# Second attention: the score products on the two halves of the array's rows

## What was changed

The query stack is stored once, without zeros, and a head's score products use only its own 64 rows: even heads the upper half, odd heads the lower. At each head TensorE alternates a rows product of head h with a columns product of head h^1, which lies in the other half. The parts of the maximum are stored in both halves, so that the `pick` product also takes 64 rows. Ahead of each head stands one identity product of 256 columns into the bank that the columns will write; at heads 0 and 8 three identity products of 512 columns stand ahead of the wait for the stacks. Both waits of a head now stand ahead of its first score product. VectorE copies a half of the query stacks in one instruction of 128 partitions in place of two of 64, and two fills of zeros at the start go.

```diff
--- before.py
+++ after.py
@@ -1187,8 +1187,8 @@
         stack_rows = [k[:].rearrange("p w h s e -> p (w h) s e") for k in stack]
 
         free = m.pool_a[:].rearrange("p t d -> p (t d)").bitcast(BF16)
-        Q_COLS, K_COLS = HEADS * SEQ, PAIRS * SEQ
-        qT = [free[:, p * Q_COLS:(p + 1) * Q_COLS].rearrange("p (j r t) -> p j r t", r=2, t=SEQ) for p in range(2)]
+        Q_COLS, K_COLS = PAIRS * SEQ, PAIRS * SEQ
+        qT = [free[:, p * Q_COLS:(p + 1) * Q_COLS].rearrange("p (j t) -> p j t", t=SEQ) for p in range(2)]
         kT = [free[:, 2 * Q_COLS + p * K_COLS:2 * Q_COLS + (p + 1) * K_COLS].rearrange("p (j t) -> p j t", t=SEQ) for p in range(2)]
         GROUPS, GROUP_ROWS, SLOTS = HEADS // 4, 32, 8
         scratch = m.scratch.rearrange("p t d -> p (t d)")
@@ -1262,7 +1262,7 @@
                     pe.wait_ge(xT_ok, b + 1)
                     wait(pe, n_ok, b)
                     wait(pe, v_ok, b)
-                    wait(pe, turned_v, times(pe, b, 4))
+                    wait(pe, turned_v, times(pe, b, 2))
                     wait(pe, turned_a, times(pe, b, 2))
                     for w in range(WIN):
                         k = pe.matmul(b_qkv[:, w, 0:3 * D], xT[:, w * P:(w + 1) * P], m.qkv[:], start=True, stop=True)
@@ -1274,7 +1274,7 @@
                         pe.wait_ge(k_part_ok, times(pe, b, 3) + 3)
                         pe.wait_ge(v_ok, b + 1)
                     else:
-                        pe.wait_ge(turned_v, times(pe, b, 4) + 2)
+                        pe.wait_ge(turned_v, times(pe, b, 2) + 1)
                         pe.wait_ge(turned_a, times(pe, b, 2) + 1)
                     for i in range(2):
                         out = b_stack[i].bitcast(BF16).rearrange("p (j w t) -> p j w t", j=4, w=WIN)
@@ -1285,15 +1285,17 @@
                                                  m.ident_b[:])
                         k.then_inc(stack_ps, 1)
 
-                def rows(b, p, b16, h):
+                def rows_may_start(b, b16, h):
+                    wait(pe, max_ok, b16 + (h - 1))
                     if h % 8 == 0:
-                        pe.wait_ge(turned_v, times(pe, b, 4) + (2 + h // 4))
+                        keep_busy(pe, m, b_rows[h % 2], 3)
+                        pe.wait_ge(turned_v, times(pe, b, 2) + (1 + h // 8))
                         pe.wait_ge(turned_a, times(pe, b, 2) + (1 + h // 8))
-                    wait(pe, max_ok, b16 + (h - 1))
-                    for w in range(WIN):
-                        k = pe.matmul(b_rows[h % 2][:, w * SEQ:(w + 1) * SEQ], qT[p][:, h // 2, h % 2, w * P:(w + 1) * P], kT[p][:, h // 2, :],
-                                      start=True, stop=True)
-                    k.then_inc(s_ps, 1)
+
+                def rows(p, h, w):
+                    r = slice(h % 2 * STACK, (h % 2 + 1) * STACK)
+                    return pe.matmul(b_rows[h % 2][:, w * SEQ:(w + 1) * SEQ], qT[p][r, h // 2, w * P:(w + 1) * P], kT[p][r, h // 2, :],
+                                     start=True, stop=True)
 
                 def turn_max(b, half):
                     pe.wait_ge(parts_ok, times(pe, b, 2) + (half + 1))
@@ -1307,17 +1309,21 @@
                         k = pe.transpose(b_maxT[:, w * P:(w + 1) * P], max_parts[:, half, w].rearrange("p r h -> p (r h)"), m.ident_b[:])
                     k.then_inc(maxT_ps, 1)
 
-                def columns(b, p, b16, h):
-                    if h % HALF == 0:
-                        pe.wait_ge(maxT_ok, times(pe, b, 2) + (1 + h // HALF))
-                    if h >= 2:
-                        pe.wait_ge(p_ok, b16 + (h - 1))
-                    out = b_cols[h % 2]
-                    for w in range(WIN):
-                        pe.matmul(out[:, w * SEQ:(w + 1) * SEQ], kT[p][:, h // 2, w * P:(w + 1) * P], qT[p][:, h // 2, h % 2, :],
-                                  start=(w == 0), stop=False, skip_group_check=True)
-                    pe.matmul(out.rearrange("p (w t) -> p w t", w=WIN), m.pick[:, h % HALF, :], across(maxT[:, h // HALF, :], WIN),
-                              start=False, stop=True, skip_group_check=True).then_inc(st_ps, 1)
+                def columns_may_start(b, b16, i):
+                    if i % HALF == 0:
+                        pe.wait_ge(maxT_ok, times(pe, b, 2) + (1 + i // HALF))
+                    if i >= 2:
+                        pe.wait_ge(p_ok, b16 + (i - 1))
+
+                def columns(p, h, w):
+                    r = slice(h % 2 * STACK, (h % 2 + 1) * STACK)
+                    pe.matmul(b_cols[h % 2][:, w * SEQ:(w + 1) * SEQ], kT[p][r, h // 2, w * P:(w + 1) * P], qT[p][r, h // 2, :],
+                              start=(w == 0), stop=False, skip_group_check=True)
+
+                def less_max(h):
+                    r = slice(h % 2 * STACK, (h % 2 + 1) * STACK)
+                    pe.matmul(b_cols[h % 2].rearrange("p (w t) -> p w t", w=WIN), m.pick[r, h % HALF, :],
+                              across(maxT[r, h // HALF, :], WIN), start=False, stop=True, skip_group_check=True).then_inc(st_ps, 1)
 
                 def weigh(b, p, g):
                     if g == 0:
@@ -1356,10 +1362,20 @@
                 def step(b, p, with_columns, with_rows, with_parts, with_x, with_out):
                     b16 = times(pe, b, HEADS)
                     for h in range(HEADS):
+                        if with_columns:
+                            columns_may_start(b, b16, h)
+                            pe.matmul(b_cols[(h ^ 1) % 2][:, 0:SEQ], m.ident_b[:], across(m.ident_b[:], 2), start=True, stop=True)
                         if with_rows:
-                            rows(b + 1, 1 - p, b16 + HEADS, h)
+                            rows_may_start(b + 1, b16 + HEADS, h)
+                        for w in range(WIN):
+                            if with_rows:
+                                k = rows(1 - p, h, w)
+                            if with_columns:
+                                columns(p, h ^ 1, w)
+                        if with_rows:
+                            k.then_inc(s_ps, 1)
                         if with_columns:
-                            columns(b, p, b16, h)
+                            less_max(h ^ 1)
 
                         if with_out and h == 0:
                             turn_sums(b - 1, GROUPS - 1)
@@ -1445,7 +1461,7 @@
                             act.wait_ge(st_ps, b16 + (h + 1))
                             if h % 4 == 0:
                                 wait(act, sums_ps, times(act, b, GROUPS) + (h // 4 - 1))
-                            act.activation(pT[:, h % SLOTS].rearrange("p w t -> p (w t)"), b_cols[h % 2], ACT.Exp).then_inc(p_ok, 1)
+                            act.activation(pT[:, (h ^ 1) % SLOTS].rearrange("p w t -> p (w t)"), b_cols[(h ^ 1) % 2], ACT.Exp).then_inc(p_ok, 1)
                             if h >= 4 and h % 4 == 1:
                                 keep_sums(b, h // 4 - 1)
                         if with_columns and h == 3:
@@ -1492,7 +1508,7 @@
                         if k % 2 == 0:
                             if k:
                                 g.sem_inc(gate_in, 1)
-                            g.tensor_copy(parts[:, :, k // 2, :], left).then_inc(parts_ok if k == MAX_STEPS else chain_m, 1)
+                            g.tensor_copy(parts[:, :, k // 2::8, :], left.unsqueeze(2).broadcast_to([P, WIN, 2, HALF])).then_inc(parts_ok if k == MAX_STEPS else chain_m, 1)
                         else:
                             g.tensor_tensor(rest[:], left, parts[:, :, k // 2, :], ALU.subtract).then_inc(chain_m, 1)
 
@@ -1589,8 +1605,6 @@
             @block.vector
             def _(v):
                 for p in range(2):
-                    v.memset(qT[p], 0.0)
-                for p in range(2):
                     v.memset(v1[:, p, :, :, HEAD1:GROUP_ROWS], 0.0).then_inc(set_ok, 1)
                 v.wait_ge(set_ok, 2)
                 for p in range(2):
@@ -1636,12 +1650,11 @@
                     src = normed[1][:].rearrange("p (h e) -> p h e", e=HEAD1)
                     v.tensor_tensor(src, src, stack_rows[1][:, :, part, :], ALU.subtract).then_inc(k_rest_ok, 1)
 
-                def keep_stack(b, p, half, r):
+                def keep_stack(b, p, half):
 
                     v.wait_ge(stack_ps, times(v, b, 4) + (2 * half + 1))
-                    own = slice(r * STACK, (r + 1) * STACK)
-                    v.tensor_copy(qT[p][own, 4 * half:4 * half + 4, r, :],
-                                  b_stack[0].bitcast(BF16)[own, :].rearrange("p (j t) -> p j t", t=SEQ)).then_inc(turned_v, 1)
+                    v.tensor_copy(qT[p][:, 4 * half:4 * half + 4, :],
+                                  b_stack[0].bitcast(BF16).rearrange("p (j t) -> p j t", t=SEQ)).then_inc(turned_v, 1)
 
                 def invert(b, g):
                     v.wait_ge(sumsT_ps, times(v, b, GROUPS) + (g + 1))
@@ -1688,11 +1701,9 @@
                         if with_out and h == 0:
```

(7 more changed lines are left out.)

## The program it belongs to

```python
qkv = (x @ qkv_w.T).reshape(B, N, 3, H, Dh)
q, k, v = (qkv[:, :, 0], qkv[:, :, 1], qkv[:, :, 2])
q = _rmsnorm(q, q_norm_w)
k = _rmsnorm(k, k_norm_w)
attn = jnp.einsum('bnhd,bmhd->bhnm', q * scale, k)
attn = jax.nn.softmax(attn, axis=-1)
out = jnp.einsum('bhnm,bmhd->bnhd', attn, v).reshape(B, N, C)
return out @ proj_w.T + proj_b
```

## Baseline

| what | value |
|---|---|
| measured time, median of 3 | 2484.46 us (2484.13 to 2486.15) |
| profiled execution, its time and its span | 2484.93 us, 2483.2 us |
| mean granted TensorE clock, whole program | 0.975 |
| second attention, 1570 to 2120 us: PE, DVE, ACT, POOL busy | 511.74, 466.47, 448.19, 318.83 us of 550 |
| granted TensorE clock there | 1.00 |
| maxima there (16 per sequence) | 383, so one sequence per 550 / (383 / 16) = 22.98 us |

### Its profile

The page is one execution under the profiler, slowest core; times in us unless marked ns, Lnnn a source line. Parts: engine busy times, 40 slices in busy tenths (PEclk is TensorE's granted clock), DMA queues, the critical chain, the costliest instruction groups (busy, mean ns, idle before and its releaser), DMA issues. The chain is left out here.

```text
span 2483.2 us, 58168 instructions
## 1 busy us (share of the span) xinstructions
PE 2258.4 (91%) x16993; PEld 1551.9 (62%) x16993; DVE 1903.2 (77%) x4318; ACT 1624.1 (65%) x4586; POOL 1185.8 (48%) x2156
## 2 busy tenths in 40 slices
PE   5999999999999999998979659999999999978886
PEld 3777777777777777776646435555555555536565
DVE  6777877777877777775645468888888888849996
ACT  6666666666666666663423248878888888846665
POOL 4444444344444444445701255555565565426665
PEclk9999999999999999998989869999999999999998
DMA  9100000000000000000122100000000000000000
GB/s 273 40 1 0 0 0 0 0 0 0 0 0 0 0 0 0 0 1 28 48 70 74 51 8 8 5 6 6 4 6 6 4 6 6 1 1 13 18 18 20
DMA packets 55757, 44.92 MB, mean 18 GB/s; under 512 B 6592, under 2 KB 48768, under 8 KB 55680
## 3 DMA queue, kind: packets, MB, share of 16 engines
q1 hardware_dynamic: 48176, 29.58, 4.1%
q0 software_dynamic: 6016, 13.64, 1.8%
q10 hardware_dynamic: 1488, 0.74, 0.1%
HBM read 24.02 MB, written 19.92 MB: 18 GB/s over the span
## 5 line engine op out<-in xcount | busy, mean ns | idle before, releaser
L501 POOL TENSOR_TENSOR a_probs<-a_probs,a_rden 128x256 f32<-128x256 f32 (+1 forms) x512 | 412.3, 826 | 610.5 <-DVE a_rden L588 610.5
L434 ACT ACTIVATE a_probs<-a_masked,a_nmax 128x128 f32<-128x128 f32 (+1 forms) x1024 | 451.7, 447 | 3.6 <-DVE a_nmax L582 0.6
L1685 DVE TENSOR_REDUCE q_nmax<-ps 128x2 f32<-128x512 f32 x512 | 346.2, 688 | 65.8 <-PE ps L1294 63.7
L577 DVE TENSOR_TENSOR a_masked<-ps,a_mask 128x768 f32<-128x768 f32 x256 | 245.2, 958 | 145.4 <-PE ps L295 143.8
L420 ACT ACTIVATE a_qkT<-ps 128x512 f32<-128x512 f32 x256 | 151.8, 593 | 312.9 <-PE ps L285 312.9
L1448 ACT ACTIVATE gate_up<-ps 128x512 f32<-128x512 f32 x512 | 297.2, 605 | 52.2 <-PE ps L1319 44.1
L582 DVE TENSOR_REDUCE a_nmax<-a_masked 128x2 f32<-128x256 f32 (+1 forms) x512 | 259.2, 548 | 8.9
L295 PE MATMUL ps<-a_qkT 64*128 64x128 f32 (+1 forms) x2048 | 237.8, 351 | 2.4 <-ACT a_qkT L420 0.3
L1294 PE MATMUL ps<-pool_a 128*128 128x256 bf16 x1024 | 199.7, 277 | 43.6 <-DVE q_nmax L1685 34.2
L305 PE MATMUL ps<-ident,a_probs 128*128 128x128 f32 x1536 | 209.7, 273 | 0.9 <-POOL a_probs L501 0.9
L305 PEld LDWEIGHTS ps<-ident,a_probs 128*128 128x128 f32 x1536 | 183.6, 141 | 27.2 <-POOL a_probs L501 1.9
(11 more groups left out here) (287 smaller groups left out, 4842.6 us busy)
## 6 DMA issues: line engine op xcount, KB each, us to landing
sorted_x<-pool_a SPq DMA_DIRECT2D x5, 1024.0 KB, 9.5
e_x<-sorted_x SPq DMA_DIRECT2D x80, 64.0 KB, 1.8
sorted_y<-e_y POOLq DMA_DIRECT2D x40, 128.0 KB, 2.2
x_all<-in_x SPq DMA_DIRECT2D x8, 512.0 KB, 7.5
gate_up<-in_gate_up SPq DMA_DIRECT2D x1, 4096.0 KB, 15.7
out<-f_o SPq DMA_DIRECT2D x32, 128.0 KB, 1.8
sorted_x<-b_rows,slot POOLq DMA_INDIRECT x64
sorted_x<-pool_a SPq DMA_DIRECT2D x16, 64.0 KB, 1.5
```

Source lines behind the costliest of these rows:

```text
L434: e = act.activation(probs[:, c % 2, g, part], masked[:, c % 2, g, part], ACT.Exp, bias=nmax[:, c % 2, w, g:g + 1], accum_out=den[:, c % 2 ...
L501: g.tensor_tensor(part, part, spread(rden[:, c % 2, w, :], (w + 1) * P), ALU.mult).then_inc(p_ok, 1)
L577: v.tensor_tensor(masked[:, c % 2], b_s[:, :, 0:COLS], across(row, 2), ALU.add).then_inc(masked_ok, 1)
L1685: v.tensor_reduce(nmax[:, :, h], b_rows[h % 2].rearrange("p (w t) -> p w t", w=WIN), AX.X, ALU.max, negate=True).then_inc(max_ok, 1)
```

## On the chip

Slower: a run takes 1.4% more time than it did.

The changed kernel takes 2521.32 us (median of 4; 2519.96 to 2526.2) against 2485.31 us of the kernel before in the same comparison: a ratio of 1.0145, 95% interval 1.0133 to 1.0157. It is 36 us slower. The profiled execution has a span of 2518.3 us, against 2483.2 us.

The account below looks back on a forecast made before the run. TensorE was taken to bound most of the second attention, with VectorE pacing each step's later heads. TensorE and VectorE gains together gave 0.4 us per sequence, 32 x 0.4 = 13 us, so 2472 us, range 2446 to 2497 us.

Parts of the forecast that it names:

- A head then takes 0.54 us in place of 0.65 us: Second attention: four score products overlapping fully take 0.22 us, the identity product adds 0.11 us; 1.7 us less per sequence.
- the overlap is only partial: First attention: eight 64-row products took 0.86 us against 1.28 us one after another, read as two thirds of possible overlap.
- The six products of 512 columns per sequence: At heads 0 and 8 of the second attention, these give back 1.3 us, part of it inside existing waits.
- What VectorE was to gain: Second attention: VectorE loses two query-stack copies of 0.69 us per sequence, 1.4 us in all.
- 0.2 us per sequence would have been on the path: Of VectorE's 1.4 us saved copies, perhaps this much counts, because ScalarE's copy of the keys ends about as late.
- The way to the slower side: Halves don't overlap: each head costs 0.11 us more, plus identity products; some 1 us per sequence, 2515 us; slower had 0.21.
- 0.4 us less per sequence: Second attention: combined expected gain from TensorE and VectorE, times 32 giving 13 us.

## Afterwards

### Why the prediction was wrong

The forecast was 2472 us, 13 us faster, in a range of 2446 to 2497 us; measured were 2521 us, 36 us slower.

**The main cause.** The change added more work to TensorE than it took away, in the part of the step that TensorE paces. The kernel before with the identity products and the moved waits, but with full rows, took 2527.3 us; with the moved waits alone, 2485.7 us. So the identity products cost 41.6 us, and the halves, with their single copies, gave back 6 us of it (2527.3 to 2521.3 us; the intervals of the two overlap, so this size is uncertain). With the six products of 512 columns per sequence left out of the changed kernel it took 2500.5 us, so 20.8 us of the loss is theirs. Of the remaining 15 us some 10 lie in the steady sequences (23.49 us against 23.13 us before) and are put down to the longer head, as the moved waits cost nothing; another 4 lie in the first two sequences, which took 51.2 us against 47.5 us, at a clock that stood at half for 32.8 us against 20.0 us. The shares depend on what else is in place: with the six products kept and the product at each head cut to 64 rows, a sequence at full clock took 23.35 us, so either change takes back most of the loss.

**"A head then takes 0.54 us in place of 0.65 us": this is the step that failed.** It took 0.75 us. Three of its terms held: the two halves overlap fully (a rows and a columns product of a pair start in the same hundredth of a microsecond, 0.12 us for two), `pick` has its 0.21 us of columns, and the identity product its 0.11 us. The missing term is the meeting of a 128-row product with 64-row ones, twice in every head: identity to rows took 0.21 us in place of 0.11, `pick` to the next 128-row product 0.31 us in place of 0.21. With the identity product cut to 64 rows, at the same number of columns, both gaps vanished where two heads follow each other (0.12 and 0.22 us). That is so in 5 heads of 16; behind the other 11 stands a transpose, a projection or the weighing on 128 rows, and there the halves meet a 128-row product even without the identity product. The trace shows the weight load at these places starting 0.01 us ahead of its product and not 0.11 us ahead, so that it is no longer hidden behind the product before it; why it starts late no run shows. The Trainium skill, page "TensorEngine Tiling (Array Packing)", section "Key Properties", says that changing the tiling mode, and not only the tile, drains TensorE. The gaps of 0.10 us at these changes agree. The same section of the Trainium skill's page says that different tiles can load and multiply in parallel. The pairs that start together agree too. Two gaps cost 0.20 us and the identity product 0.11 us per head; together they are more than the 0.22 us that the overlap saves.

**The price of the passage stood in the trace of the kernel before.** That the overlap is only partial was read from eight 64-row products of the first attention, which took 0.86 us. There the two products of a pair start within 0.01 us too, so the overlap is full; what lengthens the eight is in good part a passage to another shape:

```profile
303.63 0.60 PE L295 MATMUL ps<-a_qkT 64*128 64x256 f32 x4
303.85 0.38 PE L295 MATMUL ps<-a_qkT 64*128 64x256 f32 x2
304.16 0.44 PE L320 MATMUL ps<-a_pT,pool_a 128*64 128x256 f32 x2
```

(The first line holds both pairs, the second the later one alone.) From pair to pair it takes 0.22 us, from the last pair to the 128-row product behind it 0.31 us. The eight products would take 0.64 us if each pair cost as much as one product; 0.09 us of the 0.22 us above that are this passage, and another 0.10 us stand between the first pair and the second. In the second attention itself `pick` is followed after 0.31 us by the weighing, whose products have 32 columns of weights and not 128, and after 0.21 us by products of its own shape.

**The six products of 512 columns per sequence: foreseen, at somewhat too high a price.** They were priced at 1.3 us with part inside waits, and the sum took off 0.9 to 1.3 us; 0.67 us per sequence came through.

**What VectorE was to gain: freed, but not used.** Its copies of the query stacks halved (93 of 0.69 us became 45 of 0.69 us in 550 us). But its time waiting for the rows products rose from 44.8 to 121.7 us in that stretch of 550 us. Whether 0.2 us per sequence would have been on the path beside a faster TensorE was not isolated.

**The way to the slower side was named with nearly the right time, 2515 us, for a wrong reason.** It supposed that the halves don't overlap. They do, and a head still became 0.10 us longer, by the gaps. That the two come out nearly alike, 0.11 and 0.10 us per head, is luck.

**Shorter heads brought no time in these runs.** The forecast was 0.4 us less per sequence, from a faster TensorE and from a VectorE with fewer copies. Two runs had heads shorter than forecast: 0.46 us with the identity product on 64 rows and 0.45 us without the product at each head, where two heads follow each other. Their sequences at a clock of 1.00 took 23.35 and 23.25 us, against 23.13 us before (both runs still had the six products of 512 columns). The time saved in the heads went into waits: in the latter run TensorE waited 27.3 us for maxima and 21.7 us for exponentials in 550 us, about 2.1 us per sequence, where the kernel before had 23.0 us for maxima as its largest. In that run VectorE waited for GpSimd's normalization factors as in the kernel before (12.9 us in 550), and in the run without any identity product more (26.5 us), with TensorE's waits for maxima behind it (40.0 us). That this chain is what holds the sequence at 23 us was not tested.

**What the forecast left out: what a faster TensorE does to its clock.** The sum counted the identity products as a cost with nothing in return. Without the product at each head the kernel took 2506.9 us, with it on 64 rows 2504.4 us, and with no identity product at all 2523.5 us, at mean granted clocks of 0.95, 0.96 and 0.90 in this stage. In the first of these TensorE, now early, waited 1.14 us for a maximum and 0.94 us for an exponential, with one head and a transpose between, and then ran at a clock of 0.50 to 0.51, the lower of its two levels (1.2 GHz), for some 7 us. A sequence with such a fall took 25.09 us against 23.25 us without; it was 8 of 22 sequences, so nearly all of that run's loss is the clock's. With no identity product at all the clock fell in every sequence, and its share can't be told from the waits'. In the changed kernel the clock is 1.00 in the whole stretch, but so it is in the kernel before, which has no identity products between its heads: they held the clock only of heads that the halves had made short, and on 64 rows they didn't hold it. Whether they do it by their work or by keeping TensorE from its waits was not separated.

### What to carry to other kernels

Price row-tiled products by the whole sequence of shapes on TensorE and not by the pair alone: every passage between 128-row and 64-row products cost 0.10 us here, about as much as 256 columns, so filler or helper products among tiled ones should have the tiled shape or stand together. Where a group of tiled products takes longer than full overlap allows, look at the starts one by one before calling the overlap partial. Before TensorE is made faster, look at what it will wait for next: if a chain through other engines sets the step, the time saved turns into gaps, and here the clock fell behind such gaps in about a third of the sequences. Compare sequences with and without a fall of the clock before the loss is put down to either. A filler product is work on the busiest engine, and must be set against what it holds; the kernel before kept its clock without any.

### What the runs showed of the hardware that was not expected

Products in different halves start out of program order. In the run with the 64-row identity product, a head's columns products come behind its identity product and its first rows product in the program, yet the first of them started at 1716.18 us, beside `pick` of the head before, while the identity product, in the half that `pick` occupied, started at 1716.30 us. So `pick`, in one half, overlapped with the next head's products in the other, and a head took 0.46 us.

The clock fell without a long stop: TensorE's longest gap was 1.2 us in the run without the identity product at each head. Ahead of the falls stood two gaps, of some 1.1 to 1.2 and 0.94 us, with one head and a transpose between them, while the changed kernel's single gap of 0.85 us per step left the clock at 1.00. But both gaps stand in every sequence of that run, and the clock fell in 8 of 22: what else decides it the runs don't show.
